# Window attention followed by a deformable convolution: scores plus bias kept in PSUM

### Which function is being tuned?

```python
k_sel = _grid_sample_zeros(k, grid)            # four-corner sampling at computed places
v_sel = _grid_sample_zeros(v, grid)
...
dots = jnp.einsum('wnqd,wnkd->wnqk', q, kw) * SCALE
bias = rel_bias[_REL_IDX]
dots = dots + bias.transpose(2, 0, 1)[None]
attn = jax.nn.softmax(dots, axis=-1)
out = jnp.einsum('wnqk,wnkd->wnqd', attn, vw)
```

### What was edited?

The sum of scores and bias is written back to the two banks it was read from, and the maximum and the subtraction read it there. The subtraction's result still goes to SBUF. Nothing else changes.

```diff
             def scores(n):
 
                 dve.wait_ge(dots_mm, n + 1)
-                dve.tensor_tensor(s_sb[:, :, :].rearrange("p (b h) q -> p b (h q)", b=NB),
-                                  ps[:, SB0:SB0 + 2, :].rearrange("p a (b k) -> p (a b) k", b=2),
-                                  w("rel").unsqueeze(1).broadcast_to([P, NB, HEADS * QK]), ALU.add)
-                dve.drain()
-                dve.tensor_reduce(mx[:, :], s_sb[:, :, :], AX_X, ALU.max)
-                dve.drain()
-                dve.tensor_tensor(s_sb[:, :, :], s_sb[:, :, :], mx[:, :].unsqueeze(2).broadcast_to([P, NS, QK]),
+                banks = ps[:, SB0:SB0 + 2, :].rearrange("p a (b k) -> p (a b) k", b=2)
+                heads = ps[:, SB0:SB0 + 2, :].rearrange("p a (n q) -> p (a n) q", q=QK)
+                dve.tensor_tensor(banks, banks, w("rel").unsqueeze(1).broadcast_to([P, NB, HEADS * QK]), ALU.add)
+                dve.drain()
+                dve.tensor_reduce(mx[:, :], heads, AX_X, ALU.max)
+                dve.drain()
+                dve.tensor_tensor(s_sb[:, :, :], heads, mx[:, :].unsqueeze(2).broadcast_to([P, NS, QK]),
                                   ALU.subtract).then_inc(s_ready, 1)
```

### What did one profiled run look like?

One profiled execution on the slowest core, in us unless ns is written; L12 is line 12 of the kernel. 1 busy time (PEld: TensorE's weight loads), 2 busy tenths in 40 slices (PEclk: granted clock), 3 DMA queues, 4 the chain that ended last, 5 costly groups with the idle time before them and its releaser, 6 DMA issues.

```text
span 6896.8 us, 154367 instructions
## 1 busy us (share of the span) xinstructions
PE 4757.5 (69%) x62060; PEld 2630.9 (38%) x62061; DVE 4303.6 (62%) x5672; ACT 2602.2 (38%) x4591; POOL 4382.8 (64%) x4258
## 2 busy tenths in 40 slices
PE   2344378878887888788877888788778878882100
PEld 1232234444444444444444444444444444441000
DVE  3545477777777777777777777777777763332221
ACT  1111134444444444444444444444444443331001
POOL 2777777777777777777777777777777730000530
PEclk8566579988988799979997999799989888876555
DMA  3122122212221222122212221222121110004127
GB/s 106 32 59 53 38 57 59 62 38 62 60 63 37 63 60 63 37 61 60 63 38 60 59 62 38 60 61 63 35 52 39 36 30 13 6 5 158 58 64 222
DMA packets 339323, 394.83 MB, mean 57 GB/s; under 512 B 78296, under 2 KB 213848, under 8 KB 337240
## 3 DMA queue, kind: packets, MB, share of 16 engines
q1 hardware_dynamic: 202968, 241.20, 11.7%
q0 software_dynamic: 135680, 143.93, 10.0%
HBM read 231.15 MB, written 152.11 MB: 56 GB/s over the span
## 4 chain that ended last, share of the span: by engine, by line
PE 42%; DVE 17%; POOL 13%; issue 10%; DVEq 6%; DMA 5%; ACT 5%; PEldq 1%; SPq 1%; ACTq 0%; PEld 0%; POOLq 0%
PE ps L1393 12%; POOL big L533 11%; PE ps L1404 6%; PE ps L1413 5%; PE ps L1427 4%; PE ps L1276 3%; PE ps L1307 3%; PE ps L1438 2%; DVEq L966 2%; PE ps L1379 2%; POOL big L554 2%; DVE big L994 2%; ACT big L665 2%; DVE big L965 2%; ACT big L684 2%
## 5 line engine op out<-in xcount | busy, mean ns | idle before, releaser
L533 POOL DMA_INDIRECT big<-kv_table,big x4096 | 4232.8, 1033 | 1352.6 <-issue 1241.5
L1393 PE MATMUL ps<-big,cst 32*64 32x256 f32 x18432 | 987.6, 435 | 315.5 <-ACT big L665 160.9
L994 DVE TENSOR_TENSOR big<-big,ps 128x512 f32<-128x512 f32 x1152 | 722.9, 683 | 732.4 <-PE ps L1393 729.8
L665 ACT ACTIVATE big<-ps 128x512 f32<-128x512 f32 x1152 | 604.1, 596 | 1114.7 <-PE ps L1393 1114.5
L1393 PEld LDWEIGHTS ps<-big,cst 32*64 32x64 f32 x18432 | 525.4, 148 | 900.8 <-issue 841.2
L1404 PE MATMUL ps<-big,wgt 128*128 128x512 f32 x1152 | 721.3, 717 | 0.0
L616 ACT ACTIVATE big<-big 128x1024 f32<-128x1024 f32 x256 | 270.5, 1057 | 892.8 <-DVE big L959 892.5
L1413 PE MATMUL ps<-big,wgt 128*128 128x512 f32 x1152 | 541.2, 617 | 30.2 <-DVE gm L835 22.3
L929 DVE TENSOR_TENSOR big<-big 128x1024 f32<-128x1024 f32 x256 | 314.4, 1228 | 337.9 <-DMA big<-kv_table,big 318.0
L1427 PE MATMUL ps<-big 64*32 64x144 f32 x16384 | 405.0, 330 | 135.3 <-DVE big L1003 63.6
L1317 PE MATMUL ps<-cst,big 128*128 128x128 f32 x2048 | 334.9, 318 | 214.5 <-ACT big L616 214.5
(11 more groups left out here) (151 smaller groups left out, 6646.4 us busy)
## 6 DMA issues: line engine op xcount, KB each, us to landing
kv_table<-big SPq DMA_DIRECT2D x64, 1024.0 KB, 6.8
big<-kv_table,big POOLq DMA_INDIRECT x4096
big<-x SPq DMA_DIRECT2D x128, 256.0 KB
xn_dram<-big SPq DMA_DIRECT2D x8, 2112.0 KB
y_dram<-big SPq DMA_DIRECT2D x65, 256.0 KB, 2.0
x_dram<-big SPq DMA_DIRECT2D x64, 256.0 KB
big<-y_dram SPq DMA_DIRECT2D x32, 512.0 KB, 4.3
big<-x_dram SPq DMA_DIRECT2D x32, 512.0 KB, 5.6
```

The costliest lines, as they stand in the source:

```text
L533: pool.indirect_dma_start(gat[:, n % GB, s, :], None, kv_entries[m % 2], bass.IndirectOffsetOnAxis(ap=idx[:, j * NS + s:j * NS + s + 1], a ...
L665: act.activation(wide[:, r], ps[:, bank["wide", e * KG + r], :], ACT.Copy).then_inc(wide_ev, 1)
L994: dve.tensor_tensor(samp.rearrange("p (b m k) s -> p m b k s", b=NB, m=KG)[:, r, b:b + 2, k], wide[:, r].rearrange("p (b s) -> p b s", b=2 ...
L1393: ins = pe.matmul(ps[a * 64:(a + 1) * 64, bank[name, e * KG + r], b * NQ * PP:(b + 1) * NQ * PP] .rearrange("p (q s) -> p q s", s=PP), c(n ...
```

### How long did it take before?

| | before |
|---|---|
| median of 3 executions | 6886.38 us (6875.9 to 6892.18) |
| the profiled execution | 6898.68 us, span 6896.8 us |
| TensorE busy | 4757.5 us (69%) |
| VectorE busy | 4303.6 us (62%) |
| ScalarE busy | 2602.2 us (38%) |
| GpSimd busy | 4382.8 us (64%) |
| the 4096 gathers of GpSimd (L533) | busy 4232.8 us, mean 1033 ns, median 944 ns, idle before them 1352.6 us, of which issue 1241.5 us |
| mean of a gather, 106 to 900 us / 900 to 5590 us | 1004 ns / 1038 ns |
| VectorE's waits for gathers, whole span | 318.0 us in 40 waits |

### What was predicted before the run?

GpSimd's gathers were taken to set the pace in the first stretch, a chain over TensorE, VectorE and ScalarE later. Saving 18 us there plus some of 7.2 us made 20 us: 6866 us, range 6842 to 6896.

### Faster or slower?

Run time stayed within half a per cent, down by 0.43%.

The changed kernel takes 6853.15 us (median of 8 executions, 6848.01 to 6870.52) against 6886.35 us beside it (6875.9 to 6893.12): a ratio of 0.9957, 95% interval 0.9946 to 0.9968, some 30 us less. The forecast was 6866 us, in a range of 6842 to 6896. One execution of all that are told here ran in a slower state and is left out of the ratios: 7952.1 us at a mean granted clock of 0.574, against 0.81 to 0.82 in the others, of the kernel with the change in pairs 0 to 39 alone.

What follows compares the result with a forecast made beforehand.

Steps and rivals of the forecast that it cites:

- That the collision ends: GpSimd's gathers starting just after VectorE's subtraction begins take 1.88 us against 0.95 normally; scores read from PSUM should stop this.
- That PSUM adds nothing: VectorE's addition, reduction and subtraction: no added duration seen; addition from PSUM takes 1222 ns, subtraction from SBUF 1227.
- the forecast's slower outcome: PSUM write and read-back costs 0.1 us more in each of three operations over 219 later pairs: 6930 us; slower, chance 0.11.
- 18 us from the first stretch: First 37 pairs, where VectorE waits for gathers: 0.48 us a pair saved by ending the subtraction's hold on GpSimd.
- 0.96 us of lengthening: First stretch: 16 gathers a pair, each 60 ns over the median; half put down to the subtraction, half to the weighting product.
- That later stalls go for nothing: Behind the first stretch, lengthened gathers (mean 1038 ns) also go, but GpSimd only gets further ahead of consumers not waiting.
- 2 of its 20 us: Behind the first stretch: some of the 7.2 us of waits saved, bringing the forecast gain from 18 to 20 us.
- the 7.2 us of later waits: VectorE's waits for gathers behind the first stretch, out of 318.0 us in the whole span.

### Why was the prediction right in direction and too small?

The main cause of the measured gain is that the subtraction no longer lengthens GpSimd's gathers. With nothing but the 16 maxima moved to PSUM, and the sum of scores and bias left in SBUF, the kernel took 6856.6 us (ratio 0.9961), about as the changed one did (6853.15, ratio 0.9957). GpSimd's loop gets shorter by that, which is worth about half of the gain in the first 40 pairs and half behind them.

- **That the collision ends** was right. A gather that started inside the subtraction took 1.88 us before and takes 0.94 us now; the mean of the later gathers fell from 1038 to 999 ns.
- **That PSUM adds nothing** was right. The three operations together take 10 ns a pair more, not the 0.3 us that the forecast's slower outcome assumed.
- **18 us from the first stretch**, with half of each pair's 0.96 us of lengthening put down to the subtraction: the right place, mis-sized in its working. With the change in the first 40 pairs alone the kernel took 6874.6 us (ratio 0.9977, some 16 us). That this lies near 18 us owes something to luck. The subtraction's share of the lengthening was 11 us of some 37, under a third and not half, and VectorE began the weighting of pair 40 only 8.4 us earlier in the mean of the five traces where the early subtractions don't collide than in that of the four where they do.
- **That later stalls go for nothing**, because GpSimd would only get further ahead of consumers that don't wait for it, failed, and it is the step that made the forecast short: it gave the pairs behind the first stretch some 2 of its 20 us. With the change from pair 40 on alone the kernel took 6875.3 us (ratio 0.9974, some 18 us). The forecast had read the 7.2 us of later waits in one trace as all that GpSimd could cost there. But in that execution the consumers were slow. In a second one of the same kernel, 6869.2 us and faster than any other on record, the last weighting began as the last gather landed, and the chain of waits ran through GpSimd for the last 423 us up to that weighting. Once started, GpSimd never waited longer than 0.3 us in either: the end of its 4096 gathers, 5587.4 and 5583.4 us, was a floor under the attention, only 18 us below the last weighting even in the slower execution. After the change its gathers end at 5548.8 us, with 123 us in which it waits for buffers.
- Two runs bear on the pace itself. With one gather of 16 left out from pair 40 on, and the subtraction unchanged, the kernel took 6871.8 us (ratio 0.9976); a filler on GpSimd that gave the changed kernel the old later pace brought it to 6870.3 us (ratio 0.9969). Each is about halfway between the two kernels; the intervals of single runs overlap with their neighbours, and the reading rests on all of them together.

What stays open: of the later half, VectorE's waits for gathers beyond pair 40 come to 6.4 and 8.3 us in the two traces of before, less than the 14 to 18 us of the timed runs. The rest goes along with TensorE's time at 1.2 GHz, the lower of its two levels, between 900 us and the last weighting: 1069 and 1009 us in the two traces of before, 1019 to 1039 us in the four kernels that give about half of the gain, 945 to 998 us in the three that give all or nearly all of it. One kernel alone varies by 60 us in this. TensorE's clock was also lowest where it had least to do (granted 0.59 from 106 to 900 us of the kernel before, where it is busy for 39% of the time, 0.89 from 900 to 5600 us, where it is busy for 82%), so the time at 1.2 GHz may follow from late consumers as well as make them late. The order of events isn't shown.

### What carries over to other kernels?

An engine that never pauses is a floor under its stage, even where nobody is seen waiting for it: compare the end of its work with the end of the stage, since a faster execution can run onto it, as one of two traces did here. When GpSimd issues gathers all the time, look for VectorE operations with two SBUF operands; moving one small operand, here the 16 maxima, to PSUM freed the gathers at no cost to VectorE (the maximum took 1228 ns for 1220, the subtraction 1221 for 1227). A gain of some tenths of a per cent can't be placed by one pair of traces, since the same stretch moved by 10 us or more between executions; splitting the change by part of the loop, and timing each part several times, placed it.

### What did the runs show of the hardware that was not expected?

The collision is one-sided. A gather that met the subtraction took up to twice its time, but the subtraction itself took 1224 ns at least and 1286 ns at most before the change (median 1226). It met a gather under way at its start in 201 of 256 cases, and took 1226 ns in their mean, against 1232 ns in the other 55. Nor was such a gather lengthened: those under way when a subtraction started took 0.94 to 0.96 us. Only a gather that starts after the subtraction is held, until about the end of the subtraction: one that started 0.1 us into it took 1.9 us, one 0.9 us into it 1.1 us.
